# Six of fourteen key rows moved inside K by GpSimd, the residual kept in four buffers, eight key rows projected

### What is the reference?

```python
# layer 0: attention over a 7x7 window, x padded by 3
q = einsum('bchw,oc->bohw', x, Wq)
k = einsum('bchw,oc->bohw', xp, Wk)
v = einsum('bchw,oc->bohw', xp, Wv)
kp, vp = _unfold(k, 7), _unfold(v, 7)            # kp also gets rel_h, rel_w
attn = softmax((q * kp).sum(channels of a group), over the 49 places)
x = x + (attn * vp).sum(over the 49 places)      # t0
# layer 1, per token of 128 channels
t = t0 + _L1_attn_ref(_ln_t(t0), ...)            # norm, cos, products of cos, norm, FFN of 2048, norm
t = t + _stu(_ln_t(t), ...)                      # the long convolution over 4096 tokens
```

### Which lines change?

Of the 14 key rows of each strip but the first, the six that it shares with the strip before are moved inside `K` by GpSimd (`pool_keep_rows`): rows 8 to 13 go to rows 0 to 5, for the first set of channels with an addition that turns the row pattern of one place into that of the other. TensorE then projects eight rows (two halves of 280 columns instead of 490), and ScalarE copies those. The move waits for the last scores of the strip before, and stands on GpSimd behind the first root of `fin` and ahead of `pool_choose`, which now comes ahead of the second root. The residual stays where it is written, in one of four buffers that are used in turn, and the three copies are gone. The tiles of the feed-forward output are spread anew: 8 to 10 beside the query projection (before 8 to 12), and 11 to 15 in units 0 to 3 (before 13 to 15 in units 0 to 2). The unread matmuls beside the projection of the first three strips are 20 instead of 12, and twelve stand in the filter part.

```diff
 KROWS, KCOLS = ROWS + WIN - 1, WW + 2 * PAD
+KEPT = KROWS - ROWS
 PQ = 8
...
         K = [sb(f"st_K{s}", [P, KROWS, KCOLS]) for s in range(2)]
+        shift = sb("st_shift", [P, KEPT, KCOLS], BF16)
         Q = [sb(f"st_Q{s}", [P, 2 * NPAIR, PQ * PQ]) for s in range(2)]
...
         at = sb("st_at", [P, P])
-        t0, t0m, t0g = (sb("st_" + n, [P, NPAIR, P]) for n in ("t0", "t0m", "t0g"))
+        t0, t1, t2 = (sb("st_" + n, [P, NPAIR, P]) for n in ("t0", "t1", "t2"))
         n0, arg, turns, c, x1 = (sb("st_" + n, [P, NPAIR, P]) for n in ("n0", "arg", "turns", "c", "x1"))
         late = sb("st_late", [P, 5, STOK])
-        y, tfin, x1b, t0f = (late[:, n].rearrange("p (r c) -> p r c", r=NPAIR) for n in range(4))
-        tt_sb, chosen = late[:, 4], late[:, 3].rearrange("p (r h e) -> p r h e", r=NPAIR, h=2)
+        y, tfin, x1b, t3 = (late[:, n].rearrange("p (r c) -> p r c", r=NPAIR) for n in range(4))
+        tt_sb = late[:, 4]
+        t0 = [t0[:], t1[:], t2[:], t3]
+        chosen = [t.rearrange("p r (h e) -> p r h e", h=2) for t in t0]
         uhl = sb("st_uhl", [P, NPAIR, 2, P], F16)
...
         filters = Filters(nc, ctx, keep, h[:].rearrange("p f t -> p (f t)"), late[:].rearrange("p n t -> p (n t)"), (psF, psH))
+        filters.unread = pers["identb"][:], pers["hotA"][:].rearrange("p h w -> p (h w)")[:, 0:SPARE]
         OUT_EARLY = {4: (0,), 5: (1, 2), 6: (3, 4), 7: (5,), 8: (6, 7)}
...
         DRAIN_BACK = 5
-        OUT_LATE = {0: (13,), 1: (14,), 2: (15,)}
+        OUT_LATE = {0: (11,), 1: (12, 13), 2: (14,), 3: (15,)}
         names = ("one win_ready strip_in k_ready q_ready v_ready xt_ready k_copied q_copied v_copied xt_copied "
                  "scores_ready scores_read probs_ready turned_first turned_second pt_first pt_second pv_done out_read t0_ready "
-                 "t0_kept turns_off cos_ready qf_ready qt_ready qt_copied h_ready relu_even relu_odd "
-                 "ffn_done ffn_read x1b_kept t0g_kept stack_const t_ready t_masked t_chosen tt_ready tt_copied tt_stored u_ready u_stored t0f_kept "
+                 "turns_off cos_ready rows_kept qf_ready qt_ready qt_copied h_ready relu_even relu_odd "
+                 "ffn_done ffn_read x1b_kept stack_const t_ready t_masked t_chosen tt_ready tt_copied tt_stored u_ready u_stored "
                  "var_mid root_mid var_fin root_fin eps_added "
...
         def pe_keys(pe, i):
             wait(pe, "scores_read", 16 * i)
+            first = (KEPT if i else 0) * KCOLS
+            half = (NX - first) // 2
             flat = pers["xpad"][:].rearrange("p h w -> p (h w)")[:, KCOLS * ROWS * i:KCOLS * ROWS * i + NX]
...
                 for n in range(2):
-                    cols = slice(n * NX // 2, (n + 1) * NX // 2)
-                    pe.matmul(psS[2 * s + n][:, 0:NX // 2], pers["wk"][:, s, :], flat[:, cols], start=True, stop=False)
-                    mm = pe.matmul(psS[2 * s + n][:, 0:NX // 2], pers["identb"][:], hot[:, cols], start=False, stop=True)
+                    cols = slice(first + n * half, first + (n + 1) * half)
+                    pe.matmul(psS[2 * s + n][:, 0:half], pers["wk"][:, s, :], flat[:, cols], start=True, stop=False)
+                    mm = pe.matmul(psS[2 * s + n][:, 0:half], pers["identb"][:], hot[:, cols], start=False, stop=True)
                 mm.then_inc(S["k_ready"], 1)
         def pe_unread(pe, i, u, n):
...
                                start=True, stop=True)
-                if fin and m % 4 == 3:
-                    if m == 15:
-                        mm.then_inc(S["q_ready"], 1)
-                    pe_output(pe, i - 3, 8 + m // 4)
-                if not fin and m in (7, 11, 15):
-                    if m == 15:
-                        mm.then_inc(S["q_ready"], 1)
-                    pe_unread(pe, i, 0, 4)
+                if m == 15:
+                    mm.then_inc(S["q_ready"], 1)
+                if fin and m in (3, 9, 15):
+                    pe_output(pe, i - 3, 8 + m // 6)
+                if not fin and m % 4 == 3:
+                    pe_unread(pe, i, 0, 5)
             if fin:
-                pe_output(pe, i - 3, 12)
                 wait(pe, "tt_copied", i - 3)
...
             for r in range(NPAIR):
-                mm = pe.transpose(psT[0:EH, r * P:(r + 1) * P], chosen[:, r, 0, :], pers["ident"][:])
+                mm = pe.transpose(psT[0:EH, r * P:(r + 1) * P], chosen[k % 4][:, r, 0, :], pers["ident"][:])
             mm.then_inc(S["tt_ready"], 1)
         def pe_qt(pe, k, att, i=None):
...
                 if fin:
-                    for f in range(8, 13):
+                    for f in range(8, 11):
                         pe_output(pe, i - 3, f)
...
         def act_keys(act, i):
-            wait(act, "scores_ready", 8 * i)
+            first = (KEPT if i else 0) * KCOLS
+            half = (NX - first) // 2
             for s in range(2):
                 act.wait_ge(S["k_ready"], 2 * i + s + 1)
+                wait(act, "rows_kept", 2 * i - 1 + s)
                 kf = K[s][:].rearrange("p h w -> p (h w)")
                 for n in range(2):
-                    ins = act.copy(kf[:, n * NX // 2:(n + 1) * NX // 2], psS[2 * s + n][:, 0:NX // 2])
+                    ins = act.copy(kf[:, first + n * half:first + (n + 1) * half], psS[2 * s + n][:, 0:half])
                 ins.then_inc(S["k_copied"], 1)
         def act_copies(act, i, ffn):
...
                 v.wait_ge(S["xt_copied"], i + 1)
-                wait(v, "t0_kept", i)
-            v.tensor_tensor(t0[:, r, :], at[:], xt[:, r, :], ALU.add).then_inc(S["t0_ready"], 1)
+                wait(v, "tt_ready", i - 3)
+            v.tensor_tensor(t0[i % 4][:, r, :], at[:], xt[:, r, :], ALU.add).then_inc(S["t0_ready"], 1)
         def dve_mid1(v, ch, k):
-            v.wait_ge(S["t0_kept"], k + 1)
-            norm_stats(v, ch, t0m, stm, mvm, "var_mid")
+            v.wait_ge(S["t0_ready"], 4 * (k + 1))
+            norm_stats(v, ch, t0[k % 4], stm, mvm, "var_mid")
         def dve_mid1b(v, ch, k):
-            norm_scale(v, ch, t0m, n0, mvm, vm, "root_mid", 2 * k + 1)
+            norm_scale(v, ch, t0[k % 4], n0, mvm, vm, "root_mid", 2 * k + 1)
         def dve_mid2(v, ch, k):
...
             ch.link(v.tensor_tensor(y[:], y[:], rows("be2"), ALU.add))
-            v.wait_ge(S["t0f_kept"], k + 1)
             wait(v, "t_masked", k)
-            v.tensor_tensor(tfin[:], y[:], t0f[:], ALU.add).then_inc(S["t_ready"], 1)
+            v.tensor_tensor(tfin[:], y[:], t0[k % 4], ALU.add).then_inc(S["t_ready"], 1)
             v.wait_ge(S["t_ready"], k + 1)
         def dve_fin4(v, ch, k):
...
+        def pool_keep_rows(pool, i):
+
+            pool.wait_ge(S["scores_ready"], 8 * i)
+            old, new = slice(ROWS, KROWS), slice(0, KEPT)
+            pool.tensor_tensor(K[0][:, new], K[0][:, old], shift[:], ALU.add).then_inc(S["rows_kept"], 1)
+            pool_copy(pool, K[1][:, new].rearrange("p h w -> p (h w)"), K[1][:, old].rearrange("p h w -> p (h w)"))\
+                .then_inc(S["rows_kept"], 1)
+
         def pool_root(pool, ch, name, mv, vv, count):
...
         def pool_choose(pool, k):
             pool.wait_ge(S["t_ready"], k + 1)
-            pool.tensor_tensor(chosen[:], tfin.rearrange("p r (h e) -> p r h e", h=2),
+            half = chosen[k % 4]
+            pool.tensor_tensor(half, tfin.rearrange("p r (h e) -> p r h e", h=2),
                                pers["half"][:].unsqueeze(1).unsqueeze(3).to_broadcast([P, NPAIR, 2, EH]), ALU.mult)\
...
             pool.wait_ge(S["t_masked"], k + 1)
-            pool.tensor_tensor(chosen[:, :, 0, :], chosen[:, :, 0, :], chosen[:, :, 1, :], ALU.add).then_inc(S["t_chosen"], 1)
+            pool.tensor_tensor(half[:, :, 0, :], half[:, :, 0, :], half[:, :, 1, :], ALU.add).then_inc(S["t_chosen"], 1)
         def pool_step(pool, roots, i, att=True, mid=True, ffn=True, fin=True, more=True):
...
                 pool_windows(pool, i)
-            if fin:
-                pool.wait_ge(S["t0g_kept"], i - 2)
-                wait(pool, "tt_ready", i - 3)
-                pool_copy(pool, t0f[:], t0g[:]).then_inc(S["t0f_kept"], 1)
-            if ffn:
-                wait(pool, "t0f_kept", i - 2)
-                pool.wait_ge(S["t0_kept"], i - 1)
-                pool_copy(pool, t0g[:], t0m[:]).then_inc(S["t0g_kept"], 1)
-                pool.wait_ge(S["t0g_kept"], i - 1)
             if mid:
-                wait(pool, "turns_off", 2 * (i - 1))
-                pool.wait_ge(S["t0_ready"], 4 * i)
-                pool_copy(pool, t0m[:], t0[:]).then_inc(S["t0_kept"], 1)
                 pool_root(pool, roots, "mid", mvm, vm, 2 * i - 1)
...
                 pool_root(pool, roots, "fin", mvf, vf, 2 * (i - 3) + 1)
+            if more:
+                pool_keep_rows(pool, i + 1)
+            if fin:
+                pool_choose(pool, i - 3)
                 pool_root(pool, roots, "fin", mvf, vf, 2 * (i - 3) + 2)
-                pool_choose(pool, i - 3)
```

(7 more changed lines are left out.)

### What does the profiler show before the change?

The page is one execution under the profiler, slowest core; times in us unless marked ns, Lnnn a source line. Parts: engine busy times, 40 slices in busy tenths (PEclk is TensorE's granted clock), DMA queues, the critical chain, the costliest instruction groups (busy, mean ns, idle before and its releaser), DMA issues. The chain is left out here.

```text
span 966.0 us, 26035 instructions; the slowest of 8 cores (954.9 to 966.0 us)
## 1 busy us (share of the span) xinstructions
PE 808.0 (84%) x10290; PEld 659.9 (68%) x10290; DVE 640.7 (66%) x2188; ACT 512.8 (53%) x1205; POOL 500.3 (52%) x631
## 2 busy tenths in 40 slices
PE   0699969999998998999989849538889989899854
PEld 0466746678686785776867637537888888888744
DVE  4448774543755466636654644526999999999972
ACT  3355444764737537546375213016778777777730
POOL 4110442535345155372451542203999999999970
PEclk9799989999999799999997768858999999999986
DMA  7262140000010010010000000034000000010002
GB/s 156 87 141 51 40 61 13 1 13 2 2 27 5 2 28 2 2 29 2 18 2 1 18 1 17 17 104 149 8 7 13 8 10 11 7 14 7 12 9 49
DMA packets 45049, 27.64 MB, mean 29 GB/s; under 512 B 31344, under 2 KB 40704, under 8 KB 44416
## 3 DMA queue, kind: packets, MB, share of 16 engines
q1 hardware_dynamic: 41936, 25.18, 11.6%
q10 hardware_dynamic: 2992, 0.80, 0.5%
HBM read 19.10 MB, written 4.78 MB: 25 GB/s over the span
## 5 line engine op out<-in xcount | busy, mean ns | idle before, releaser
L1835 DVE SCALAR_TENSOR_TENSOR cm_A<-cm_ring,s_V,cm_A 128x256 f32<-128x256 f32 x336 | 159.7, 475 | 1.1 <-PE cm_ring L1684 0.5
L616 PE MATMUL st_psF<-k_w2T,st_h 128*128 128x128 f32 x1024 | 155.7, 304 | 0.5 <-DVE st_late L899 0.5
L1835 DVE SCALAR_TENSOR_TENSOR cm_B<-cm_ring,s_V,cm_B 128x256 f32<-128x256 f32 x320 | 151.9, 475 | 0.0
L616 PEld LDWEIGHTS st_psF<-k_w2T,st_h 128*128 128x128 f32 x1024 | 136.1, 209 | 20.7 <-issue 19.7
L824 DVE CUSTOM_DVE_ANT_0 st_Sm<-st_psS,k_mask 128x196 f32<-128x196 f32 x256 | 76.9, 356 | 89.1 <-PE st_psS L532 80.3
L1891 POOL TENSOR_TENSOR cm_PA<-cm_PA,cm_ZA 128x512 f32<-128x512 f32 x80 | 102.1, 1277 | 51.9 <-ACT cm_ZB L1772 51.9
L729 ACT COPY st_PT<-st_psT 98x512 f32<-98x512 f32 x128 | 74.7, 584 | 86.4 <-PE st_psT L549 86.2
L1684 PE MATMUL cm_ring<-s_mhl,cm_X1hi 128*128 128x128 f16 (+1 forms) x1152 | 102.6, 218 | 14.7 <-DVE cm_B L1835 13.5
L1684 PE MATMUL cm_ring<-s_mhl,cm_X0hi 128*128 128x128 f16 (+1 forms) x1152 | 103.3, 220 | 12.1 <-DVE cm_B L1835 11.3
L721 ACT ACTIVATE st_Pr<-st_Sm,st_nmax 128x196 f32<-128x196 f32 x256 | 96.3, 449 | 17.2 <-DVE st_nmax L824 17.2
L1891 POOL TENSOR_TENSOR cm_PB<-cm_PB,cm_ZB 128x512 f32<-128x512 f32 x80 | 102.5, 1281 | 0.0
(11 more groups left out here) (324 smaller groups left out, 1537.5 us busy)
## 6 DMA issues: line engine op xcount, KB each, us to landing
pr_x<-in_x_dram SPq DMA_DIRECT2D x4, 512.0 KB, 8.2
st_strip<-in_x_dram SPq DMA_DIRECT2D x8, 256.0 KB, 3.3
s_f<-table_f SPq DMA_DIRECT2D x1, 2048.0 KB, 11.0
st_h<-in_L_ffn_M_phi_plus_dram SPq DMA_DIRECT2D x16, 128.0 KB, 2.9
st_h<-n_L_ffn_M_phi_minus_dram SPq DMA_DIRECT2D x16, 128.0 KB, 3.2
u_dram<-st_uhl SPq DMA_DIRECT2D x64, 32.0 KB
fw_u<-u_dram SPq DMA_DIRECT2D x8, 256.0 KB, 6.5
s_f2g<-table_f SPq DMA_DIRECT2D x1, 2048.0 KB, 13.6
```

Of the source, the lines that this page charges most:

```text
L616: mm = pe.matmul(psF[:, r * P:(r + 1) * P], h[:, f, r * P:(r + 1) * P], tok["w2T"][:, f, :], start=(f == 0 and r == 0), stop=(f == FT - 1) ...
L1835: v.scalar_tensor_tensor(out=sums(s), in0=term(z, i), scalar=value, in1=so_far, op0=ALU.mult, op1=ALU.add).then_inc(d_summed, 1)
```

### How long did it take before?

| | before |
|---|---|
| time, median of 3 runs | 980.45 us (964.86 to 991.52) |
| the profiled execution | 967.81 us, its span 966.0 us |
| span of the eight cores | 954.9 to 966.0 us |
| TensorE matmul busy | 808.0 us (84%), 10290 instructions |
| VectorE busy | 640.7 us (66%) |
| ScalarE busy | 512.8 us (53%) |
| GpSimd busy | 500.3 us (52%) |
| mean granted TensorE clock of the cores | 0.925 to 0.938 of full speed |

### Did it help?

Faster: a run takes 3.2% less time than it did.

| | before | after |
|---|---|---|
| median | 974.67 us (964.86 to 991.52, 4 runs) | 935.64 us (935.14 to 937.03, 4 runs) |
| ratio of undisturbed runs | 1 | 0.9679, 95% interval 0.9641 to 0.9718 |
| profiled execution, its span | 967.81 us, 966.0 us | 935.73 us, 934.0 us |
| spans of the cores | 954.9 to 966.0 us | 923.6 to 934.0 us |
| TensorE matmul busy | 808.0 us | 790.3 us |

The ratio leaves disturbed executions out, so it is not the quotient of the medians; by it the kernel before stands at 935.64 / 0.9679 = 966.7 us, and the change took off 31 us. That is faster by 3.2%, twice the 16 us of the forecast, and 0.4 us under the low end of the range.

A forecast was written before the change was run, and what follows sets the result against it. TensorE was taken to set the pace in the attention strips, busy 58.38 of 61.50 us. Terms 12.4 + 5 + 2 - 3.6 gave some 16 us off the undisturbed 966 us: 950 us, range 936 to 968.

The forecast's parts named there:

- Eight key rows: Key projection on TensorE: 280 instead of 490 columns a half, 1.77 us less in each of seven strips, 12.4 us.
- The stall at the cosine: VectorE's chain in the strips: begun 3.7 us earlier without the residual's copies, counted as 5 us over all strips.
- The drain: After the strips, where nothing else covers the residual's copies: 2 us off.
- The unread matmuls: Strips 0 to 2: eight more each, 0.15 us apiece, 3.6 us of cost; twelve in the filter part fall into a wait.
- The new spread of the tiles: Two output tiles moved out of the projection fill part of TensorE's gap, so the strips' gain counts only 5 us.
- GpSimd's moves: Row moves come while GpSimd waits for VectorE, ready before ScalarE copies the new keys; no cost.
- The stall should no longer hold: Cosine chain on VectorE: begun 3.7 us earlier, it should no longer hold VectorE, which it did for 2.94 us.
- The way to slower, a clock that falls for want of work: TensorE's clock halves for a stretch, some 7 us in each of five strips, 985 us; slower by over 2% 0.06.

### Why was the prediction half right?

It said faster, by 16 us; it was 31. The likeliest case was within 2%, and the chance of faster by over 2% was put at 0.35. The main cause of the gain is that GpSimd's three copies of the residual left the path of the mid norm: with the four buffers alone the old kernel ran at 0.9826 (0.9712 to 0.9940) of its time, 17 us less (6 to 28), and with the copies put back into the changed kernel 21 of its 31 us were gone.

Steps below are strips of the staggered loop; steps 4 to 6 are the three ahead of the last.

- **Eight key rows, forecast 12.4 us.** Right: a half (one of the four matmul pairs of a key projection) takes 0.60 instead of 1.03 us, and with fourteen rows projected again the kernel took 0.9788 instead of 0.9679 of the time, 10.5 us; steps of 59.6 us became 57.8. What the step did not see is that the rows are worth this only without the copies. With the copies there, eight rows left steps 4 to 6 at 185.8 to 192.2 us together, no less than the 184.1 to 191.3 of the kernel before; in the two steps ahead they saved some 5 us there too.
- **The stall at the cosine, forecast 5 us over all strips.** This term failed, by its size. Mechanism and place were right: the copies delayed the mid norm by 3.74 us, VectorE stood 2.94 us at the cosine, came late to the scores' maximum, and TensorE waited 0.96 us. But the wait was priced at its own length, within TensorE's idle 3.1 us. At that length it is about right: a step with the wait at full clock took 61.0 us, 1.2 more than one without, an estimated 5 us over four strips. The rest is the clock. Steps with a fall took 61.4 to 66.5 us, and on the slowest core steps 4 to 6 took 191.3 us, against 179.5 with the four buffers alone. The forecast had the step's clock of 0.89 before it, and did not ask what made it. With the four buffers alone the clock stood at 1.00 in these steps on all eight cores, with no matmul less than before. Over all eight kernels that were run, it fell in 65 of 72 such steps in the three that have such GpSimd copies, and in 2 of 120 in the five that have none. How lateness brings the falls is shown in part. On three cores of the kernel before eight of nine waits of 0.93 to 0.99 us for the maximum had a fall behind them; on the other five cores the falls began 8 us earlier in the step, behind two waits of 0.54 us for ScalarE at which the clock holds in nearly all steps without the copies. Why it falls there stays open. TensorE: Matmul & The Clock Gate, of the Trainium skill, describes under "A second HAM failure mode: psum-queue depth-cycling" a kernel in which the engine "micro-idles between MM groups frequently enough" that the clock goes to and fro between its levels; the falls here agree in that each had short waits ahead of it, of 0.5 to 1.7 us.
- **The drain, forecast 2 us.** Too small, though how much is the drain's own is not shown. From the last strip's x to the end the slowest core became 13.7 us shorter (479.1 to 465.4), the cores' median 7 us (472.4 to 465.5). The four buffers alone did as much (462.3 to 468.6 us on the eight cores), and with the copies put back it was 472.1 to 474.8. On the slowest core the clock of the last strip rose from 0.86 to 1.00. VectorE's stall at the drain's cosine fell from 7.54 to 4.62 us, but is no measure of the time: with fourteen rows projected again it was 10.48 us on the slowest core, and this stretch took 462.0 to 466.3 us on the eight. The choice ahead of the second root, given nothing in the sum, shortened waits of TensorE by 2.7 and 2.4 us; with it put back the kernel's ratio moved from 0.9679 to 0.9687, within the noise.
- **The unread matmuls, forecast 3.6 us of cost, nothing for the twelve in the filter part.** Not measured by themselves. The second of all steps lasts 60.6 to 68.1 us on the cores after, 64.0 to 69.4 before, with clock falls in both, which hides an amount of this size.
- **The new spread of the tiles, no term of its own.** With the old spread the kernel took about 8 us more: four steps were 0.3 us longer, one was 1.8 us longer, and one core had a fall of the clock that cost 9.7 us.
- **GpSimd's moves, forecast free.** Right: they are over before the keys are projected, and ScalarE does not wait for them.
- **The stall should no longer hold.** Not quite: 1.13 us are left, since with eight rows TensorE gets ahead of VectorE, which writes the last piece of the residual behind its last norm. With fourteen rows the stall was gone.
- **The way to slower, a clock that falls for want of work.** It did not come. With 1.7 us less work a step the clock held at 1.00: TensorE is busy 55.8 of 57.8 us after.

One path through the changes, each run's ratio to the kernel before: four buffers 0.9826, with spread, unread matmuls and order as well 0.9788, with the eight rows as well 0.9679. By the spans of the profiled executions that is 966.0, 948.1, 942.9 and 934.0 us. The intervals of the first two ratios overlap, so their 4 us rest on the traces: 0.3 us in each of steps 3 to 6 and 1.8 us in step 2.

### What carries over to other kernels?

Where the page shows TensorE's clock below 1.0 in the middle of dense work, look on every core at what waits stand ahead of each fall, and price a wait that can be taken out by what a step takes with a fall and without, not by its own length alone. The wait nearest to a fall need not be the one to take out: on five cores here the falls began behind waits that stayed, and were gone with the copies. Copies on an engine with time to spare are not free when a norm on another engine waits for them: four buffers in turn took 17 us off here without removing one matmul. Work taken from the bound engine pays only when the next engine is not late, so undo parts one at a time: the rows were worth 10.5 us with the buffers and nothing in the steady steps without them.

### What did the runs show of the hardware?

- All falls of TensorE's clock to 1.2 GHz in the middle steps had short waits ahead of them: one of 0.93 to 1.7 us, or two of 0.54 us. Neither decides it: one wait of 0.93 us was followed by no fall, and the two of 0.54 us stand in every such step, most of which kept 2.4 GHz. The same program in the same step kept it on seven cores (58.1 us) and lost it on the eighth (67.8 us).
- All eight cores ran the middle steps of the changed kernel, TensorE busy 55.8 of 57.8 us, at a granted clock of 1.00 but for one step of one core.
- VectorE's seven products of 128x64 f32, two tensors of SBUF each, took 4.59 us beside GpSimd's copies and 2.15 us alone. GPSIMD Engine Reference, of the Trainium skill, names under "Specifications" contention with VectorE instructions that have two SBUF inputs; this trace agrees, with more than a doubling.
